# Local attention: one product of 128x1024 and one copy of 128x1024 per tile in place of two halves each

**Profile.** The page is one execution under the profiler, slowest core; times in us unless marked ns, Lnnn a source line. Parts: engine busy times, 40 slices in busy tenths (PEclk is TensorE's granted clock), DMA queues, the critical chain, the costliest instruction groups (busy, mean ns, idle before and its releaser), DMA issues. The chain is left out here.

```text
span 1700.8 us, 40999 instructions
## 1 busy us (share of the span) xinstructions
PE 1573.2 (92%) x14986; PEld 805.6 (47%) x14986; DVE 1392.4 (82%) x2956; ACT 1182.9 (70%) x2452; POOL 800.1 (47%) x621
## 2 busy tenths in 40 slices
PE   6699999999999999979999998999999989799897
PEld 4122223222222322245676765667677755444454
DVE  6799999999999999668999996689999968443355
ACT  6188888888888888856788874278887744555421
POOL 3512222222222214339888891388888825654301
PEclk9599999999999999999999999999999999999999
DMA  6104110000000000111223222222242222000001
GB/s 190 53 25 138 35 42 21 21 20 21 20 21 21 22 22 17 50 58 45 60 56 81 62 56 67 73 56 56 57 98 60 52 58 68 1 1 2 1 19 32
DMA packets 125210, 79.10 MB, mean 47 GB/s; under 512 B 51438, under 2 KB 111904, under 8 KB 124758
## 3 DMA queue, kind: packets, MB, share of 16 engines
q1 hardware_dynamic: 122774, 75.24, 16.9%
q10 hardware_dynamic: 1152, 0.71, 0.2%
q0 software_dynamic: 1088, 0.55, 0.1%
HBM read 42.65 MB, written 16.79 MB: 35 GB/s over the span
## 5 line engine op out<-in xcount | busy, mean ns | idle before, releaser
L1263 DVE TENSOR_REDUCE hd_top<-kept_pair 128x1 f32<-128x512 f32 x1024 | 624.0, 682 | 32.5 <-PE kept_pair L1094 32.2
L1231 ACT ACTIVATE hd_E<-kept_pair 128x1024 f32<-128x1024 f32 x512 | 524.5, 1025 | 87.9 <-PE kept_pair L1110 66.5
L1094 PE MATMUL kept_pair<-l_K,l_Q 48*128 48x512 bf16 x1024 | 343.1, 396 | 19.0 <-PEq L474 14.2
L1127 PE MATMUL kept_pair<-hd_E,l_V 128*32 128x256 f32 x4096 | 328.1, 392 | 18.0 <-ACT hd_O L1206 17.8
L1110 PE MATMUL kept_pair<-l_Q,l_K 50*128 50x512 bf16 x1024 | 310.8, 384 | 1.0 <-ACT hd_E L1231 0.9
L1038 POOL TENSOR_TENSOR hd_inv<-hd_OS,hd_minus 128x16 f32<-128x16 f32 x30 | 87.3, 2909 | 424.2 <-ACT hd_OS L1219 411.6
L1995 POOL TENSOR_TENSOR w_inv<-w_ss,w_mhalf 128x16 f32<-128x16 f32 x64 | 186.5, 2913 | 0.0
L1889 ACT ACTIVATE kept_pair<-kept_pair,w_nb 128x128 f32<-128x128 f32 x512 | 178.5, 365 | 6.5 <-DVE w_nb L2081 4.7
L1984 POOL TENSOR_TENSOR w_C<-w_C,w_N 128x1024 f32<-128x1024 f32 x64 | 151.1, 2361 | 57.6 <-DVE w_N L2055 57.5
L1127 PEld LDWEIGHTS kept_pair<-hd_E,l_V 128*32 128x32 f32 x4096 | 81.9, 108 | 171.4 <-issue 124.9
L1110 PEld LDWEIGHTS kept_pair<-l_Q,l_K 50*128 50x128 bf16 x1024 | 59.0, 94 | 194.4 <-issue 183.7
(11 more groups left out here) (272 smaller groups left out, 2826.4 us busy)
## 6 DMA issues: line engine op xcount, KB each, us to landing
w_VA<-w_V SPq DMA_DIRECT2D x127, 128.0 KB, 2.3
l_Q<-q_parts SPq DMA_DIRECT2D x181, 32.0 KB
l_K<-k_parts SPq DMA_DIRECT2D x168, 32.0 KB
m<-early_rows SPq DMA_DIRECT2D x64, 64.0 KB, 1.7
f_H<-m SPq DMA_DIRECT2D x32, 128.0 KB, 2.9
f_X<-m SPq DMA_DIRECT2D x16, 256.0 KB, 2.9
q_parts<-pj_ptq SPq DMA_DIRECT2D x8, 384.0 KB, 3.2
k_parts<-pj_ptk SPq DMA_DIRECT2D x8, 384.0 KB, 2.9
```

What stands on the lines that cost most here:

```text
L1094: nc.tensor.matmul(px[:, :], Q[m.j][rows, m.z, b, t * P:(t + 1) * P], K[m.j][rows, b, k * 512:(k + 1) * 512], start=True, stop=True).then_ ...
L1127: last = nc.tensor.matmul(pO[VW * b:VW * b + VW, cols], V[n.j][:, b * NT + g, :], E[g % SLOTS][:, b, cols], start=(g == 0 and half == 0), ...
L1231: nc.scalar.activation(E[g % SLOTS][:, 2 * k:2 * k + 2, :], pS[k][:, :, :], ACT.Exp).then_inc(exped[k], 1)
L1263: nc.vector.tensor_reduce(top2[m.z][:, ROW_ORDER[q], k:k + 1], pX[slot][:, :], AX.X, ALU.max).then_inc(topped, 1)
```

**Timings so far.**

| what | before |
|---|---|
| time, median of 3 | 1702.63 us |
| span of the profiled execution | 1700.8 us |
| local attention of the two layers, first to last weighing (L1739) | 785.3 to 1374.6 us, with a feed-forward between |
| TensorE busy, of the span | 1573.2 us (92%) |
| VectorE busy | 1392.4 us (82%) |
| ScalarE busy | 1182.9 us (70%) |
| GpSimd busy | 800.1 us (47%) |
| 770 to 1010 us: busy of 240 us | PE 233.75, DVE 220.13, ACT 190.27, POOL 213.10 |
| 790 to 1010 us: VectorE idle before the add L2097, on PE L1746 | 12.2 us in 26 times |
| 790 to 1010 us: ScalarE idle before the copy L1896, on PE L1724 | 41.1 us in 47 times |
| granted TensorE clock, 770 to 1010 us | 1.00 |

**Task.**

```python
WINDOW, HEADS, DIM_HEAD = 64, 8, 64
q, k = l2norm(q) * qs, l2norm(k) * ksc
q, k = rotary_xpos(q, k)
# local_attention: windows of 64 queries, each sees its own window and the one before
sim = jnp.einsum('bhwid,bhwjd->bhwij', bq, bk)
sim = jnp.where(mask, -jnp.finfo(sim.dtype).max, sim)
attn = jax.nn.softmax(sim, axis=-1)
out = jnp.einsum('bhwij,bhwjd->bhwid', attn, bv)
...
x = x + o @ wo
```

**Patch.** The semaphores of the softmax (`exped`, `inverted`, `scaled`, `e_turned`, `et_ready`) were one for each half of the heads and are now one for a tile. VectorE makes one reciprocal of 8 sums and one product of 128x1024. TensorE still turns the two halves at the same two places of its order; the first now waits for the whole product, and only the second signals. ScalarE copies both halves in one copy of 128x1024, behind the second turn.

```diff
@@ -1486,7 +1486,7 @@
      added, rotated, qk_turned, q_ready, k_ready, scored, biased, weighed, ot_ready, y_made, y_ready) = (
         s.sem(n) for n in "v_made v_ready squared summed clamped inv_ready spun "
         "added rotated qk_turned q_ready k_ready scored biased weighed ot_ready y_made y_ready".split())
-    exped, inverted, scaled, e_turned, et_ready = (s.sems(n) for n in "exped inverted scaled e_turned et_ready".split())
+    exped, inverted, scaled, e_turned, et_ready = (s.sem(n) for n in "exped inverted scaled e_turned et_ready".split())
     made, gated, hid_ready = (s.sem(n) for n in ("made", "gated", "hid_ready"))
     down_made, down_taken, var_out, rstd_out, shift_out, done = (
         s.sem(n) for n in ("down_made", "down_taken", "var_out", "rstd_out", "shift_out", "done"))
@@ -1689,8 +1689,7 @@
 
             def turn_c(t):
                 pe.wait_ge(rotated, t.k + 1)
-                for half in range(2):
-                    reach(pe, et_ready[half], t.k - 1)
+                reach(pe, et_ready, t.k - 1)
                 for z in range(2):
                     for p in range(PAIRS):
                         last = nc.tensor.transpose(pS[t.u][:, z, p, :], C[:, t.u, z, p * P:(p + 1) * P], ident[:, :])
@@ -1719,14 +1718,14 @@
                 last.then_inc(scored, 1)
 
             def turn_e(t, r):
-                pe.wait_ge(scaled[r], t.k + 1)
+                pe.wait_ge(scaled, t.k + 1)
                 for p in range(PAIRS):
                     last = nc.tensor.transpose(pS[t.u][:, r, p, :], E[:, r, p, :], ident[:, :])
-                last.then_inc(e_turned[r], 1)
+                if r == 1:
+                    last.then_inc(e_turned, 1)
 
             def weigh(t):
-                for r in range(2):
-                    pe.wait_ge(et_ready[r], t.k + 1)
+                pe.wait_ge(et_ready, t.k + 1)
                 pe.wait_ge(ht_ready, min(t.k + 5, TILES * (t.layer + 1)))
                 pe.wait_ge(v_low[t.u], 16 * (t.per(2) + 1))
                 reach(pe, v_high[t.u], 16 * (t.per(2) + t.u))
@@ -1768,8 +1767,7 @@
                 if before:
                     pe.wait_ge(hid_ready, KT * before[0] + before[1] + 1)
                 elif p < 2:
-                    for half in range(2):
-                        pe.wait_ge(et_ready[half], tiles - 1 + p)
+                    pe.wait_ge(et_ready, tiles - 1 + p)
                 else:
                     pe.wait_ge(spun, 2 * tiles)
                 rows = width[k]
@@ -1881,19 +1879,20 @@
                 reach(act, y_made, t.k)
                 nc.scalar.copy(OT[:, :, :], pO[:, :, :]).then_inc(ot_ready, 1)
 
-            def exp(t, r):
+            def exp(t):
                 act.wait_ge(biased, t.k + 1)
-                reach(act, inverted[r], t.k)
-                for p in range(PAIRS):
-                    i = PAIRS * r + p
-                    last = nc.scalar.activation(pS[t.u][:, r, p, :], pS[t.u][:, r, p, :], ACT.Exp, bias=nb[:, t.u, i:i + 1],
-                                                accum_out=tot[:, i:i + 1])
-                last.then_inc(exped[r], 1)
-
-            def take_et(t, r):
-                act.wait_ge(e_turned[r], t.k + 1)
+                reach(act, inverted, t.k)
+                for r in range(2):
+                    for p in range(PAIRS):
+                        i = PAIRS * r + p
+                        last = nc.scalar.activation(pS[t.u][:, r, p, :], pS[t.u][:, r, p, :], ACT.Exp, bias=nb[:, t.u, i:i + 1],
+                                                    accum_out=tot[:, i:i + 1])
+                last.then_inc(exped, 1)
+
+            def take_et(t):
+                act.wait_ge(e_turned, t.k + 1)
                 reach(act, weighed, t.k)
-                nc.scalar.copy(ET[:, r, :, :], pS[t.u][:, r, :, :]).then_inc(et_ready[r], 1)
+                nc.scalar.copy(ET[:, :, :, :], pS[t.u][:, :, :, :]).then_inc(et_ready, 1)
 
             def gate(n, k):
                 m = CHUNK[n]
@@ -1911,8 +1910,8 @@
                 last.then_inc(done, 1)
 
             def step(layer, n):
-                run(layer, n, (take_k, 1), (take_q, 1), (square, 3), (take_et, 0, 0), (take_et, 0, 1), (take_h, 4),
-                    (exp, 1, 0), (exp, 1, 1), (take_o, 0))
+                run(layer, n, (take_k, 1), (take_q, 1), (square, 3), (take_et, 0), (take_h, 4),
+                    (exp, 1), (take_o, 0))
 
             def attention(layer):
                 first = layer * CHUNKS
@@ -1922,7 +1921,7 @@
                 for n in range(-1, TILES - 1):
                     step(layer, n)
                 gate(first, 0)
-                run(layer, TILES - 1, (take_et, 0, 0), (take_et, 0, 1))
+                run(layer, TILES - 1, (take_et, 0))
                 gate(first, 1)
                 run(layer, TILES - 1, (take_o, 0))
                 gate(first, 2)
@@ -2076,19 +2075,18 @@
 
             def bias(t):
                 dve.wait_ge(scored, t.k + 1)
-                for r in range(2):
-                    reach(dve, exped[r], t.k - 1)
+                reach(dve, exped, t.k - 1)
                 nc.vector.tensor_reduce(nb[:, t.u, :], pS[t.u][:, :, :, :].rearrange("p r a t -> p (r a) t"), AX.X, ALU.max, negate=True)\
                     .then_inc(biased, 1)
 
-            def scale_e(t, r):
-                dve.wait_ge(exped[r], t.k + 1)
-                reach(dve, e_turned[r], t.k)
-                sl = slice(PAIRS * r, PAIRS * (r + 1))
-                nc.vector.reciprocal(rec[:, sl], tot[:, sl]).then_inc(inverted[r], 1)
-                dve.wait_ge(inverted[r], t.k + 1)
-                nc.vector.tensor_tensor(E[:, r, :, :], pS[t.u][:, r, :, :], rec[:, sl].rearrange("p (h a) -> p h a", a=1).broadcast_to([P, PAIRS, P]), ALU.mult)\
-                    .then_inc(scaled[r], 1)
+            def scale_e(t):
+                dve.wait_ge(exped, t.k + 1)
+                reach(dve, e_turned, t.k)
+                nc.vector.reciprocal(rec[:, :], tot[:, :]).then_inc(inverted, 1)
+                dve.wait_ge(inverted, t.k + 1)
+                nc.vector.tensor_tensor(E[:, :, :, :].rearrange("p r h c -> p (r h) c"), pS[t.u][:, :, :, :].rearrange("p r h c -> p (r h) c"),
+                                        rec[:, :].rearrange("p (h a) -> p h a", a=1).broadcast_to([P, 2 * PAIRS, P]), ALU.mult)\
+                    .then_inc(scaled, 1)
 
             def add_x(t):
                 dve.wait_ge(y_made, t.k + 1)
@@ -2136,7 +2134,7 @@
                 feed.end_stats(dve, n)
 
             def step(layer, n):
-                run(layer, n, (spin, 2, 0), (bias, 0), (spin, 2, 1), (sum_squares, 2), (take_v, 1), (clamp, 2), (scale_e, 0, 0), (scale_e, 0, 1),
+                run(layer, n, (spin, 2, 0), (bias, 0), (spin, 2, 1), (sum_squares, 2), (take_v, 1), (clamp, 2), (scale_e, 0),
                     (add_x, -1))
 
             def attention(layer):
@@ -2155,8 +2153,8 @@
                         feed.normalise(dve, first + c, slice(2 * (part - 3), 2 * (part - 2)))
                 run(layer, TILES - 2, (bias, 0), (take_v, 1))
                 feed_take(first)
-                run(layer, TILES - 2, (scale_e, 0, 0), (scale_e, 0, 1), (add_x, -1))
-                run(layer, TILES - 1, (bias, 0), (scale_e, 0, 0), (scale_e, 0, 1), (add_x, -1))
+                run(layer, TILES - 2, (scale_e, 0), (add_x, -1))
+                run(layer, TILES - 1, (bias, 0), (scale_e, 0), (add_x, -1))
                 feed_take(first + 1)
                 hidden(first, 0)
                 feed_stats(first + 2)
```

**Predicted.** The prediction took TensorE to bound the attention stretches, with a loop through ScalarE before the weighing. It added 30 us (0.47 us a tile, 64 tiles) to 1702.6 and gave 1732 us, range 1722 to 1741.

**Outcome.**

| | before | after |
|---|---|---|
| time, median | 1703.19 us (4 runs) | 1722.58 us (4 runs, 1719.89 to 1725.39) |
| span of the profiled execution | 1700.8 us | 1723.5 us |
| attention period of one tile, start of weighing to start of weighing | 8.13 us | 8.45 us |
| first to last weighing of the two layers | 785.3 to 1374.4 us: 589.1 us | 787.2 to 1396.1 us: 608.9 us |
| 770 to 1010 us, busy of 240 us: PE, DVE, ACT | 233.75, 220.13, 190.27 | 224.21, 209.80, 177.24 |

The account below looks back on a forecast made before the run.

Parts of the forecast that it names:

- TensorE's list sets the period: Attention stretches: TensorE's instructions run almost back to back and set the time per tile, with one gap, before the weighing.
- the gap before the weighing is closed through ScalarE: TensorE's second turn, ScalarE's copy to ET and take of the turned rows, then the weighing, which needs both copies.
- the product would bring nothing: VectorE's merged reciprocal and product save some 0.3 us a tile, which only lengthens its idle time before the add.
- the weighing would begin 0.47 us later in every tile: Whole copy behind the second turn delays the take of the rows and the weighing; 30 us for 64 tiles.
- the length of the whole copy: ScalarE's pass over 128x1024 from PSUM was put at 1.063 us, against 0.589 us for the half's copy.
- the 0.18 us in its rows: Before the change, from the end of ScalarE's take of the turned rows (907.03) to the weighing's first weights (907.21).
- 64 tiles: Number of tiles over which the 0.47 us delay was counted, giving 30 us.
- The way to the other side: VectorE, busy 220 of 240 us, sets the period; 0.3 us a tile returns, near 1684 us; chance of faster 0.05.

**Why the prediction was right in its direction and cause, and too high by half.**

Main cause. The changed kernel is 19.4 us slower (1722.58 us against 1703.19, ratio 1.0113) because the copy of the turned weights to SBUF (ET) lies between TensorE's second turn and its weighing, and TensorE has only the values' matmuls to do there, which end before the copy and the take of the turned rows (0.27 us, behind the copy on ScalarE) do. In halves, only the second half's copy of 0.589 us was in this loop and the first half's ran under the scores; merged, all 1.013 us are in it. The period of a tile went from 8.13 to 8.45 us, and 62 periods of 0.32 us are 19.8 us; TensorE's busy time per period stayed at 7.99 us, so all of it is idle time of TensorE. With the copy alone merged the kernel took 1722.85 us (ratio 1.0114), with the product alone merged 1704.2 us (1.0001). With both merged but the two turns put next to each other, ahead of the scores, it took 1703.8 us (1.0002): the longer copy costs where it stands between the second turn and the weighing, and did not cost when it ran under the scores. The Trainium skill, "Perfetto Trace Analysis", section "Optimizing Scalar/DVE Operations", says it both ways: larger operations help where the engine is saturated, and where ScalarE or VectorE is not saturated but causes bubbles on another engine, breaking its instructions up may let work end sooner. The traces agree: ScalarE was busy 190 of 240 us in the kernel before, and the merged copy made TensorE's bubble, its idle time before the weighing, 0.32 us longer (0.46 against 0.14 us).

That TensorE's list sets the period, and that the gap before the weighing is closed through ScalarE: right. With ScalarE's take of the turned rows put between the half copies of the kernel before, and nothing else changed, it took 1689.78 us (0.9924), and the gap was gone.

That the product would bring nothing: right. The product fell from 2 x 0.692 to 1.225 us, but VectorE's busy time in ten periods fell only from 74.05 to 73.75 us, and the rest of each longer period it idled before its reciprocal and its add. The first turn did not wait for the whole product, which ended 0.42 us ahead of it.

That the weighing would begin 0.47 us later in every tile, 30 us in all: this step failed. It was 0.32 us a tile, 19.4 us in all, below two thirds of the forecast. The time still lay inside the range of 1722 to 1741 us, by 0.6 us, and that is luck: no term of the sum stood for what made it shorter. (The sum itself, 1702.6 plus 30, is 1732.6 us and not 1732.) Two terms were off. The smaller: the length of the whole copy was taken from a square of the same size (1.063 us), and the copy took 1.013, so the take of the rows ended 0.43 us later after the second turn (1.82 us against 1.39). The larger was left out: merging the halves also took away one of the two waits that the weighing makes for ET. Before, its first weights came 0.18 us behind the last release of ScalarE; after, 0.07 us. The kernel before with that one edit, one semaphore for both half copies, ran at 8.02 us a tile and took 1696.43 us (0.9963). The traces show one semaphore instruction of TensorE less between ScalarE's last release and these weights, in it as in the changed kernel. So the sum is +0.43 for the copy and -0.11 for the wait, +0.32 us a tile. The prediction had read the 0.18 us in its rows and left it in its sum as it was. It also counted 64 tiles where there are 62 periods, 1 us more at its price.

The way to the other side, that VectorE sets the period and 0.3 us a tile comes back: VectorE did not. It had a little less to do in each tile (73.75 us in ten periods, not 74.05) and the tile took longer, and with the product alone merged the time stayed as it was.

**What to carry to other kernels.**

Before two halves of an operation are merged, look at what each half's end released and what its first half ran under: merging saves a fixed cost (here 0.16 us of ScalarE's busy time a tile, and 0.03 us of VectorE's) and moves the first half's work behind the last producer, which is a loss where a saturated engine waits there. Where the engine that does the copy idles and the one that waits is full, change the order instead: moving a take of 0.27 us out from behind the second half's copy was worth 0.21 us a tile. Count the waits in front of the bottleneck's instruction too: where one engine makes several of the things it waits for, they can count up one semaphore, which was worth 0.11 us a tile here.

**What the runs showed of the hardware.**

One more semaphore wait in front of TensorE's weighing cost 0.11 us a tile, although its condition had been met before the last one was: the delay from ScalarE's last release to the first weights was 0.18 us with two waits for ET (period 8.13 us) and 0.07 us with one (8.02 us), steady over both layers. The records of TensorE's semaphore instructions show the cost: with two waits for ET three such instructions stood ahead of the weights and the last, of 0.05 us, ran after the one that was held up by ScalarE; with one wait there were two, and none ran after it. From the end of the one held up to the weights it was 0.131 us and 0.025 us. The Trainium skill, "Perfetto Trace Analysis", section "Identifying Dependency Chains", says that an instruction that waits on several engines may have EventSemaphore instructions put in ahead of it for the additional conditions; the traces agree.

The profile's releaser was of little help for this gap. With two waits it put the gap down to "issue", though ScalarE held it: with the take of the turned rows moved ahead of the second half's copy the gap closed (7.92 against 8.13 us a tile). In the changed kernel it named ET's copy, though the take behind it came last: with the take moved ahead of the whole copy the weighing started 1.70 us after the second turn and not 1.89.
